# Making generated weights inside the last steps of the attention ahead of the one that uses them

## The edit

`generate` and its block go away. `cross_attention` of sublayer 10 loads the arrays behind its first context tiles and mask. In its last turn GpSimd makes one weighted sum in each of the eight steps, with three tensor operations where VectorE had two; a second tile, `other`, holds the second product. ScalarE takes the tanh in step 11, behind its own last work; VectorE multiplies by W and adds B in step 13, behind the last output. Five semaphores are added to the block.

```diff
+        if generated is not None:
+            g, g_arrived, g_fetch = sc.weights("t_gen", "t_gen")
+            other = sc.sb("generated_other", [P, max(width for _, width in GENERATED.values())])
+            s_g_step, s_g_sum, s_g_tanh, s_g_last = ...
@@ sync: behind the context tiles and the mask
+            if generated is not None:
+                g_fetch(sp)
@@ gpsimd
+            def weighted_sum(n):
+                at, width = list(GENERATED.values())[n]
+                mine = slice(at, at + width)
+                weight = [g("wl")[:, 2 * n + a:2 * n + a + 1].to_broadcast([P, width]) for a in range(2)]
+                if n == 0:
+                    g_arrived(pool)
+                    g_link(pool.tensor_copy(generated[:, GEN_WIDTH:GEN_WIDTH + 4], g("norms")))
+                else:
+                    pool.wait_ge(s_g_sum, n)
+                g_link(pool.tensor_tensor(generated[:, mine], g("sub0")[:, mine], weight[0], ALU.mult))
+                g_link(pool.tensor_tensor(other[:, 0:width], g("sub1")[:, mine], weight[1], ALU.mult))
+                pool.tensor_tensor(generated[:, mine], generated[:, mine], other[:, 0:width], ALU.add).then_inc(s_g_sum, 1)
...
             def step(i, n):
                 t = n // 4
                 if exists(i, n - 1):
                     unit(i, n - 1)
...
                 if n % 4 == 2 and tile_exists(i, t):
                     base(i, t)
+                if generated is not None and isinstance(i, int) and i == TURNS - 1 and n < len(GENERATED):
+                    weighted_sum(n)
@@ scalar, end of step
+                if generated is not None and isinstance(i, int) and i == TURNS - 1 and n == N + 3:
+                    act.wait_ge(s_g_sum, len(GENERATED))
+                    act.activation(generated[:, 0:GEN_WIDTH], generated[:, 0:GEN_WIDTH], ACT.Tanh).then_inc(s_g_tanh, 1)
@@ vector, end of step
+                if generated is not None and isinstance(i, int) and i == TURNS - 1 and n == N + 5:
+                    dve.wait_ge(s_g_tanh, 1)
+                    dve.tensor_tensor(generated[:, 0:GEN_WIDTH], generated[:, 0:GEN_WIDTH], g("W"), ALU.mult).then_inc(s_g_last, 1)
+                    dve.wait_ge(s_g_last, 1)
+                    dve.tensor_tensor(generated[:, 0:GEN_WIDTH], generated[:, 0:GEN_WIDTH], g("B"), ALU.add).then_inc(s_g_last, 1)
@@ program
-        def third_self():
+        def decoder_attentions():
             with nc.sbuf_tensor("generated", [P, GEN_WIDTH + 4], F32) as generated:
+                cross("t_cross", r8, mask, generated=generated)
                 third_self_with(generated)
...
-            generate(core, "t_gen", "t_gen", generated)
```

More of the change, by code:

```diff
@@ L1971, in mlp, with cross_attention @@
         sc.close_block()
-def cross_attention(core, name, weights, context, scale, mask=None):
+GENERATED = {}
+_at = 0
+for _name, _width in (("ca", 384), ("cp", 128), ("cf", 512), ("cm", 512),
+                      ("ca_b", 3), ("cp_b", 128), ("cf_b", 4), ("cm_b", 128)):
+    GENERATED[_name] = (_at, _width)
+    _at += _width
+GEN_WIDTH = _at
+def cross_attention(core, name, weights, context, scale, mask=None, generated=None):
     nc, X = core.nc, core.X
@@ L2018, in cross_attention @@
             fold_bf = sc.sb("fold_bf", [P, J, S], BF16)
+        if generated is not None:
+            g, g_arrived, g_fetch = sc.weights("t_gen", "t_gen")
+            other = sc.sb("generated_other", [P, max(width for _, width in GENERATED.values())])
+            s_g_step, s_g_sum, s_g_tanh, s_g_last = sc.sem("g_step"), sc.sem("g_sum"), sc.sem("g_tanh"), sc.sem("g_last")
         s_ctx = [sc.sem(f"ctx{n}") for n in range(2)]
@@ L2110, in base @@
                 pool.tensor_tensor(xt, xt, spread(bo[:], 1, 1), ALU.add).then_inc(s_base, 1)
+            if generated is not None:
+                g_link = Link(pool, s_g_step, 0)
+            def weighted_sum(n):
[10 more added lines that the diff above has]
+                pool.tensor_tensor(generated[:, mine], generated[:, mine], other[:, 0:width], ALU.add).then_inc(s_g_sum, 1)
             def step(i, n):
@@ L2425, in step @@
                     last_values(i, n // 4, n + 1)
-            turns(dve, step)
[L2428 to L2470, removed]
+                if generated is not None and isinstance(i, int) and i == TURNS - 1 and n == N + 5:
[3 more added lines that the diff above has]
+                    dve.tensor_tensor(generated[:, 0:GEN_WIDTH], generated[:, 0:GEN_WIDTH], g("B"), ALU.add).then_inc(s_g_last, 1)
+            turns(dve, step)
         sc.close_block()
@@ L3196, in generated_as, with cross @@
             return at
-        def cross(name, scale, mask=None):
-            cross_attention(core, name, name, context, scale, mask)
+        def cross(name, scale, mask=None, generated=None):
+            cross_attention(core, name, name, context, scale, mask, generated)
         def quantised():
             quantised_ffn(core, "q_ffn", "q_ffn", hT_all)
-        def third_self():
+        def decoder_attentions():
             with nc.sbuf_tensor("generated", [P, GEN_WIDTH + 4], F32) as generated:
+                cross("t_cross", r8, mask, generated=generated)
                 third_self_with(generated)
@@ L3227, in program @@
             9: quantised,
-            10: lambda: cross("t_cross", r8, mask),
-            11: third_self,
+            10: decoder_attentions,
             12: fourth,
```

## What the kernel has to compute

```python
Wl[0] * sub[0] + Wl[1] * sub[1]   # a weighted sum of two stored arrays
W * tanh(weighted_sum) + B        # what the layer then uses as its weight
```

## The kernel as it stood

| what | value |
|---|---|
| measured time, median of 3 | 4349.46 us |
| profiled execution, its own time | 4342.97 us |
| its span in the profile | 4340.9 us |
| busy: PE, DVE, ACT, POOL | 81%, 63%, 55%, 57% |
| loading `pack_t_gen`, issue to landing | 11.7 us |
| POOL, two full 128x512 f32 tensors in, one out (L2829, L1864) | 1271, 1276 ns |
| POOL, 128x128 addition (L2110) | 0.45 us |
| one POOL instruction behind another that feeds it (L2105, L2093) | 0.16 and 0.17 us idle |
| end of a POOL normalisation to the transposes that read it (3652.95 + 1.90, then 3656.26) | 1.4 us |

### Profiler output for the unedited kernel

How to read it: one execution, slowest core, us unless ns; L and a number is a source line. 1 busy time by engine, 2 the same in 40 slices (tenths; PEclk the granted TensorE clock), 3 DMA queues, 4 the chain that set the end, 5 groups by cost and what they waited for, 6 DMA issues and landing times. The chain is left out here.

```text
span 4340.9 us, 120308 instructions
## 1 busy us (share of the span) xinstructions
PE 3507.8 (81%) x44670; PEld 2457.7 (57%) x44674; DVE 2752.2 (63%) x6958; ACT 2385.5 (55%) x5939; POOL 2454.2 (57%) x2833
## 2 busy tenths in 40 slices
PE   7999859999999489695794999977279999577766
PEld 5666646666666367364562666645156666253443
DVE  6888756666666333475443888854668888563655
ACT  6777635555555244384222777745367777453632
POOL 6666556666666442575324666645146666555733
PEclk9999979999999689897896999988589999787978
DMA  2111010000000122101221011100011110000023
GB/s 67 36 36 32 26 64 10 4 8 10 11 2 2 56 69 74 41 11 54 64 73 47 32 36 36 36 12 5 3 36 36 36 36 26 36 2 6 2 85 86
DMA packets 90222, 145.84 MB, mean 34 GB/s; under 512 B 9984, under 2 KB 66432, under 8 KB 89344
## 3 DMA queue, kind: packets, MB, share of 16 engines
q1 hardware_dynamic: 79616, 119.72, 8.6%
q0 software_dynamic: 10240, 20.99, 1.6%
HBM read 109.61 MB, written 31.06 MB: 32 GB/s over the span
## 5 line engine op out<-in xcount | busy, mean ns | idle before, releaser
L2097 POOL TENSOR_TENSOR t_cross_E<-t_cross_E,t_cross_inverse 128x1028 f32<-128x1028 f32 x128 | 243.1, 1900 | 168.5 <-DVE t_cross_inverse L2369 168.5
L2097 POOL TENSOR_TENSOR e_cross_E<-e_cross_E,e_cross_inverse 128x1028 f32<-128x1028 f32 x128 | 243.1, 1900 | 164.0 <-DVE e_cross_inverse L2369 164.0
L2097 POOL TENSOR_TENSOR a_cross_E<-a_cross_E,a_cross_inverse 128x1028 f32<-128x1028 f32 x128 | 243.1, 1900 | 158.7 <-DVE a_cross_inverse L2369 158.7
L2955 PE MATMUL l_psum<-l_ffn_w,l_hidden 128*128 128x128 f32 x1536 | 218.0, 285 | 30.8 <-POOL l_hidden L2829 30.7
L2955 PEld LDWEIGHTS l_psum<-l_ffn_w,l_hidden 128*128 128x128 f32 x1536 | 190.7, 192 | 68.8 <-POOL l_hidden L2829 41.9
L2948 PE MATMUL l_psum<-l_hT,l_ffn_w 128*128 128x512 f32 x384 | 204.4, 635 | 1.0 <-ACT l_hT L3012 0.9
L2357 DVE TENSOR_REDUCE t_cross_negtop<-t_cross_psum 128x2 f32<-128x514 f32 x256 | 165.5, 688 | 52.4 <-PE t_cross_psum L2171 50.7
L2357 DVE TENSOR_REDUCE e_cross_negtop<-e_cross_psum 128x2 f32<-128x514 f32 x256 | 165.2, 687 | 44.0 <-PE e_cross_psum L2166 41.4
L2357 DVE TENSOR_REDUCE a_cross_negtop<-a_cross_psum 128x2 f32<-128x514 f32 x256 | 165.2, 687 | 42.4 <-PE a_cross_psum L2166 40.5
L2829 POOL TENSOR_TENSOR l_hidden<-l_hidden,l_less 128x512 f32<-128x512 f32 x96 | 120.0, 1271 | 94.5 <-ACT l_hidden L3036 94.5
L3109 DVE TENSOR_TENSOR inner<-l_psum,inner 128x512 f32<-128x512 f32 x48 | 33.2, 692 | 213.2 <-PE l_psum L2940 213.2
(11 more groups left out here) (755 smaller groups left out, 11735.7 us busy)
## 6 DMA issues: line engine op xcount, KB each, us to landing
a_cross_context<-context SPq DMA_DIRECT2D x32, 546.0 KB, 3.5
e_cross_context<-context SPq DMA_DIRECT2D x32, 546.0 KB, 3.5
t_cross_context<-context SPq DMA_DIRECT2D x32, 546.0 KB, 3.5
u_moe_weights<-pack_u_moe SPq DMA_DIRECT2D x1, 5633.0 KB, 16.7
slots<-l_blank SPq DMA_DIRECT2D x6, 832.0 KB, 12.1
a_moe_x_slots<-slots SPq DMA_DIRECT2D x26, 192.0 KB, 2.8
slots<-a_moe_y_slots SPq DMA_DIRECT2D x26, 192.0 KB
c_moe_x_slots<-slots SPq DMA_DIRECT2D x26, 192.0 KB
```

Of the source, the lines that this page charges most:

```text
L2097: pool.tensor_tensor(E[:, n % N], E[:, n % N], spread(inverse[:, n % 4], SK, 2), ALU.mult).then_inc(s_unit, 1)
L2955: last = pe.matmul(psum[:, D_BANK, t * P:(t + 1) * P], hidden[:, f, t * P:(t + 1) * P], c.ffn((NF + f) * P), start=(f == 0 and t == 0), st ...
```

## On the chip

The edit hardly moved the run time (-0.26%).

| | before | after |
|---|---|---|
| median of 8 runs | 4349.05 us | 4338.84 us (4331.7 to 4347.57) |
| ratio of the times, 95% interval | | 0.9974 [0.9963, 0.9985] |
| span in the profile | 4340.9 us | 4336.9 us |
| A: first statistics of the cross attention to its last output | 539.5 us | 549.0 us |
| G: from there to the first statistics of the self attention | 29.1 us | 8.2 us |

Where the change acts the profile shows 11.3 us less. The spans differ by only 4.0 us because stages that the change does not touch took 4.4 us more ahead of it and 2.9 us more behind it in this execution; A and G are therefore read by themselves from here on.

The account below looks back on a forecast made before the run. The 29.1 us between cross attention's last output and self attention's first statistics were taken as wholly on the path; 29.1 - 9.5 (still exposed) - 4.6 (TensorE pushed back) = 15 us gained, giving 4334.5 us, range 4329 to 4341.

Parts of the forecast that it names:

- The gap that remains: Between the last output and the self attention's first statistics: 9.5 us of the 29.1 us stay exposed.
- The tanh: Behind ScalarE's last copy, ending about when the last output does: 0.3 us allowed for it.
- What GpSimd's sums take: In the attention's last turn: 3.7 us per 512-wide sum, about 3 us for the 384-wide, about 17 us for all eight.
- How far TensorE is pushed back: In steps 0 to 3, sums of 3, 1.6, 3.7 and 3.7 us overrun GpSimd's slack and delay TensorE about 4.6 us.
- The four short sums after them fit: After steps 0 to 3: the four remaining short sums fit GpSimd's slack and push TensorE back no further.
- The slack: GpSimd idles 1.5 us a step before normalisations; transposes come 1.4 us after the normalisation they need.
- The way to a slower time: GpSimd's operations take twice as long beside VectorE's and ScalarE's traffic, stretching the attention's steps over 20 us: about 4352 us.

## Afterwards

### Why the prediction was right in its direction and its range, and too high in its gain

Forecast were 4334.5 us, 15 us less, in a range of 4329 to 4341; measured were 4338.84, 10.2 us less, and 11.3 us less where the change acts in the profile.

**Main cause of the outcome.** The load of the arrays left the path, and within the measurement's spread that is the whole gain. With the load moved alone, and the sums, tanh and last operations still in a block of their own, the kernel took 0.9975 of the time before (95% interval 0.9964 to 0.9986); the full change took 0.9974 (0.9963 to 0.9985). From the attention's first statistics to the next layer's, the load alone brought 568.6 us to 556.7 and the full change to 557.3. Moving the arithmetic as well took 8.9 us more out of the gap between the layers and put 9.5 us into the attention.

**The gap that remains: near, with one term too many.** 9.5 us were forecast behind the last output; it is 8.23: 4.0 us of the two last VectorE operations and 4.2 us of the block's end and the next one's start. The forecast had put 1.0 us for a start on top of a 4.3 us end (and its parts add up to 9.4 us, where it took 9.2). In the kernel before there were two block ends, of 4.3 us behind the attention and of 1.0 us behind the weights' own block; the second went away with that block. The tanh, put at 0.3 us, was hidden: it ended 2.0 us ahead of the last output.

**What GpSimd's sums take: right.** A 512-wide sum was put at 3.7 us and took 3.5 (3677.23 to 3680.73). The Trainium skill, GPSIMD Engine Reference, section Engine selection, says that two-input elementwise work is about twice as slow on GpSimd as on VectorE. The trace agrees: a 128x512 addition took 1.26 us on GpSimd, 2.5 ns a column, and a 128x1799 product 2.03 us on VectorE, 1.1 ns a column.

**How far TensorE is pushed back: this step failed.** It was put at 4.6 us; the attention grew by 9.6. The first seven steps of the attention's last turn grew by 7.7 of them (28.29 to 35.98 us), and its drain, from the start of the normalisation before the last to the last output, by 1.7 (11.04 to 12.77). The waits alone came to 4.8 us (steps of 33.1 us with TensorE's clock held up, against 28.3 before), so 4.6 was near. Two terms were left out:

- TensorE's clock, 2.9 us. After waits of 2.23 and 2.75 us, with work between them, the granted clock went to 0.50 and the next eight transposes took 1.92 us; the same ones took 1.04 before the change. With spare transposes during the waits (one of TensorE's own waits was added and one put behind another to make room for them) the clock stayed at 1.00, those eight took 1.04 us and the steps 33.1 us instead of 36.0. The Trainium skill, TensorE: Matmul & The Clock Gate, section A second HAM failure mode, tells of a kernel in which TensorE idles briefly between groups of matmuls, often enough for the clock to go back and forth between its two levels. The trace agrees that waits this short can do it; here the loss shows in the matmuls themselves.
- "The four short sums after them fit": the last, between the last two normalisations, does not. There is no idle time between those two before the change. At full clock the drain takes 11.50 us with this sum and 10.18 without, 1.3 us more. The other 0.4 of the drain's 1.7 us come of a slow stretch of TensorE that fell later in the drain than before the change. This split depends on where the clock falls: with the slow stretch at the drain's start the sum cost only 0.5 us (11.51 against 11.04).

7.7 and 1.7 are 9.4 of the 9.6 us; 0.2 came ahead of the last turn.

**The slack was read at the wrong place, and 4.6 was near partly by luck.** The forecast took 1.4 us, read between one normalisation and its transposes, as what GpSimd could be late by at each. Before the change the third normalisation of the last turn ended only 0.06 us ahead of its transposes (3675.29 and 3675.35). Behind the fourth TensorE first needs a small product of the last context column, and it already waited 0.28 us for that. So neither had slack, and their waits became 2.23 and 2.75 us. The four first sums took 11.3 us, not the 12.0 they were put at, and GpSimd's idle time ahead of the four normalisations behind them was 6.3 us; that leaves 5.0 us, near the 4.8 seen. The sums put too long and a slack that was not there nearly cancelled.

**The way to a slower time did not come.** GpSimd's operations did not stretch beside the other engines: the normalisation took 1.90 us before and after.

**What stays open.** The 2.9 us are those of the profiled execution. With the eighth sum one step later, an edit behind the place in question, the same first wait (2.24 us) was enough to bring the clock down a step earlier. The slow work then hid in the second wait, and the steps took 33.1 us. How often each happens in the runs was not measured; runs of the changed kernel lay between 4331.7 and 4347.57 us.

### What to carry to other kernels

A change that moves a load and arithmetic is priced in two parts: here the load, which needed no engine's time, was all the gain, and the arithmetic cost inside the pipeline what it had cost outside. Whether work fits into an engine's idle time is read step by step and at the tightest consumer, not from the sum: 13.8 us of idle time could not take two pieces of 3.5 us in neighbouring steps of the last turn, where they cost 7.5 us (steps of 35.98 us with them, 28.44 without). The same two pieces in the first turn cost 2.9 us in one execution and 4.5 us in another, in which the clock fell there. A late producer of TensorE's operands can cost more than its lateness.

### What the runs showed of the hardware that was not expected

The granted clock fell after two waits of 2.23 and 2.75 us, with 3.1 us of matmuls between them, and stayed up when 1.04 and 1.26 us of each were filled with transposes that nobody reads. With the eighth sum put later it fell after the first of the two waits, 2.24 us, which the change had passed at 1.00. The fall costs 2.9 us or next to nothing (35.98 or 33.14 us for the steps, against 33.09 without it), by whether the slow matmuls lie behind the waits or ahead of one. Even with the same instructions in the same order the drain kept its clock in one execution (10.18 us, load moved alone) and lost it for a while in another (11.04 us, before).
